# First attention's output transposed by DMA, second attention's maxima as biases of eight exponentials

## The chip, the cores and the metric

The kernel runs on one core of a Trainium2 chip. The metric is device time in microseconds for one execution. Besides it a profile of one execution is used: its span, what each engine did when, and the clock that TensorE was granted (1.00 is its upper level, 2.4 GHz; 0.50 its lower, 1.2 GHz).

## What is computed

128 sequences of 128 tokens go through one embedding, one windowed attention and one attention block with two L2 norms:

```python
h = weight[token_ids]                                   # 128 x 128 tokens, 256 wide
x = layernorm(h)
q, k, v = x @ Wq + bq, x @ Wk + bk, x @ Wv + bv         # 16 heads of 64
scores = q k^T / sqrt(64), masked to j <= i and j >= i - 64
h = h + softmax(scores) v @ Wo + bo
x2 = layernorm(h)
q, k, v = x2 @ Wq2, x2 @ Wk2, x2 @ Wv2                  # 16 heads of 16
z = softmax(q k^T / sqrt(256)) v @ Wo2
h = h + gelu(l2norm(l2norm(z) @ Wff))
```

All products are in full precision: each factor is split into a high and a low half of 16 bits, and three of the four products of halves are summed.

## The kernel before

Four sequences (a group) are worked on at a time, and one round of the main loop is cut into eight steps (`STEPS`). The table `AT` gives for every kind of job the step in which its n-th piece is done, counted from the round of its group; a number over 7 lies in a later round, so that pieces of four groups are in work at once. In a step each engine runs its share of the same list in the same order: `FIRST` before the scores of the first attention and `SECOND` behind them, each with one list for even and one for odd steps. So the order on every engine is fixed when the program is built, and semaphores alone hold the engines together.

A step of TensorE (`iteration` at L868) is: the rough scores from which the maxima are taken (`for_max`), the jobs of `FIRST`, the exact transposed scores of the first attention (`scores`), the scores of the second (`scores2`), the first attention's maxima added in (L828), the jobs of `SECOND`, and last `less_max2` (L864), which subtracts the second attention's maxima in PSUM by two matmuls. The jobs are `k`, `q`, `v` (products of 512 columns), `xT` and `x2T` (transposes of the normed input), `pv` (probabilities times v, two halves per step), `o` (four transposes of the attention's output, L776), `wo`, `qk2`, `v2`, `z` (second attention's product) and `wf`. Their results go round four PSUM banks (`RG`, one after the other); a job waits until the last user of its bank has been emptied (`done`). The first attention's scores have two banks of their own (`AB`), the second's two (`EF`).

A result is emptied by ScalarE, which rounds it to the high half (`taken`, L463), and by VectorE, which subtracts that and leaves the low half (`rest`, L580). For `pv` VectorE alone takes the reciprocal of the sums (L617) and writes the scaled output to `o_f` (L619); TensorE transposes it (L776), ScalarE and VectorE split it (L485, L609) at the end of their lists, behind `v`. VectorE also takes the maxima of both attentions (L678, L693), the sums of the second (L656) and the layer norms. ScalarE takes all exponentials: for the first attention L547, for the second one pass of 1024 columns at the start of the next step (`exp2`, L512), which waits for `less_max2`. GpSimd masks and splits the first exponentials (L367 to L381), gathers the table's rows, takes the powers of -1/2 and adds residuals. SP issues the DMA: token numbers, the transposes of `qk2` (L309), the store of the output (L314) and a copy of `h2` (L321) on which the next `wo` of the first piece waits.

Of the kernel before, what the change touches and what calls it, by code (L numbers as in the profile page):

```python
# [15 lines left out]
STEPS = 8  # L16
# [3 lines left out]
def tower_kernel(nc, tok, table, wq, bq, wk, bk, wv, bv, wo, bo, wq2, wk2, wv2, wo2, wff, out):  # L20
# [40 lines left out]
    FIRST = [["x2T", "k", "wo"], ["qk2", "k", "xT", "wf"]]  # L61
    SECOND = [["z", "pv", "q", "v", "o"], ["v2", "pv", "q", "v", "o"]]
# [16 lines left out]
    STEADY = [job for s in range(STEPS) for part in range(2) for job in jobs(s, SPAN, part)]  # L79
    BANK = {(kind, n): p % 4 for p, (kind, _, n) in enumerate(STEADY)}  # L80
    LOOP = (3, NG - 1)

    def before_on_bank(it, kind, d, n):
# [3 lines left out]
                for k, dd, m in jobs(s, live_in(now - i), part)]  # L87
# [8 lines left out]
    with ctx:  # L96
# [54 lines left out]
        o_f = sb("o_f", [P, 2, 4, HD], F32)  # L151
# [7 lines left out]
        neg_max2 = sb("neg_max2", [P, 2, 2, 4], BF16)  # L159
# [75 lines left out]
        o_r = sem("o_r")  # L235
        qk2_in = [sem(f"qk2_in{b}") for b in range(2)]
        qk2_zero = sem("qk2_zero")
        s2_ps = sem("s2_ps")
        s2_less = sem("s2_less")
# [6 lines left out]
        made = {kind: sem(f"made_{kind}") for kind in AT if kind not in ("sm", "s2")}  # L246
# [20 lines left out]
        def iterations(nc_engine, body):  # L267
            for it in range(-1, NG + 2):
                body(it, live_in(it))

# [4 lines left out]
        def _(sp):  # L275
# [15 lines left out]
            def iteration(it, live):  # L291
                for s in range(STEPS):
# [5 lines left out]
                    if s == 2 and 0 in live:  # L298
# [12 lines left out]
                    if s == 5 and 2 in live:  # L311
# [3 lines left out]
                    if s == 5 and 1 in live:  # L315
# [12 lines left out]
        def _(pool):  # L328
# [31 lines left out]
            def iteration(it, live):  # L360
                for s in range(STEPS):
# [31 lines left out]
                    if s == 1 and -1 in live:  # L393
# [4 lines left out]
                        nc.gpsimd.tensor_tensor(shift[:, 0, :], mv[:, 0, :, 0], rstd[:, 0, :], ALU.mult).then_inc(ln1_sh, 1)  # L398
                    for d, t in at("wo", s, live):
# [4 lines left out]
                        nc.gpsimd.tensor_tensor(shift[:, 1, t:t + 1], mv[:, 1, t, 0:1], rstd[:, 1, t:t + 1],  # L404
                                                ALU.mult).then_inc(ln2_sh, 1)
                    if s == 3 and 2 in live:
# [18 lines left out]
                    if s == 4 and 0 in live:  # L425
# [7 lines left out]
                    if s == 5 and 2 in live:  # L433
# [4 lines left out]
                    if s == 5 and 0 in live:  # L438
                        pool.wait_ge(gathered2, count(it, 16 * T, 0, 16 * T))
                        nc.gpsimd.tensor_tensor(res1[:], res1[:], c_all[:].unsqueeze(1).broadcast_to([P, T, D]),  # L440
                                                ALU.add).then_inc(res1_ok, 1)
# [6 lines left out]
        def _(act):  # L448
# [14 lines left out]
            def taken(it, kind, d, n):  # L463
                act.wait_ge(made[kind], count(it, PER[kind], d, n + 1))
# [14 lines left out]
                elif kind == "v":  # L479
                    e, t = n // T, n % T  # L480
                    nc.scalar.activation(v_hi[:, t, e * 8:(e + 1) * 8, 0:HD], b.rearrange("p (h d) -> p h d", d=HD),  # L481
                                         ACT.Copy).then_inc(high[kind], 1)
                elif kind == "o":
                    e, t = n // T, n % T
                    nc.scalar.activation(oT_hi[:, t, e * C4:(e + 1) * C4].rearrange("p c n -> p (c n)"), b,  # L485
# [440 lines left out]
```

## Time and profile before

| | |
|---|---|
| median of 3 runs | 3072.68 us (3070.48 to 3076.77) |
| the profiled execution | 3075.16 us |
| its span in the profile | 3073.4 us |
| mean granted clock of TensorE | 0.989 |
| busy: PE, DVE, ACT, POOL | 95%, 78%, 59%, 62% |

PE is TensorE's matmul side, DVE is VectorE, ACT ScalarE, POOL GpSimd. A busy time is the union of an engine's instructions. Neighbouring instructions of one engine overlap at their ends, so the distance from start to start is shorter than the mean duration; where a chain is followed, starts are used. Matmuls are pipelined: one of 512 columns is listed with 0.38 us, while the next begins 0.216 us later. The table of stretches gives, for each stretch of the span, its length, each engine's busy time with the number of instructions, the granted clock, the share of the DMA engines and their rate. In a timeline a line is a start, a duration, the engine, the source line, the operation, what it writes from what, and in brackets the idle time before it with what ended it.

### The profile page before, as it was taken

The numbers are of one execution on the slowest core, as the hardware profiler recorded it, in microseconds if no ns is written. First come the engines' busy times: TensorE is split into PE (matmuls) and PEld (weight loads), VectorE is DVE, ScalarE is ACT, GpSimd is POOL, SyncE is SP. The second block draws the span as 40 slices with busy tenths as digits, with TensorE's granted clock in tenths as the row PEclk, the third lists the DMA queues.
The fourth block names the chain that finished last, engine by engine and source line by source line (L and its number), as shares of the span: only waits on it lengthen the run. The fifth ranks groups of instructions, "written<-read, shape, count | busy, mean of one in ns | idle before, by whom it ended". The sixth has DMA issues, their size and how long they took to land. (4 is left out here: it accounts for less than half of the span.)

```text
span 3073.4 us, 90311 instructions
## 1 busy us (share of the span) xinstructions
PE 2920.9 (95%) x37582; PEld 1872.8 (61%) x37582; DVE 2386.8 (78%) x4621; ACT 1815.7 (59%) x3340; POOL 1895.2 (62%) x1913
## 2 busy tenths in 40 slices
PE   3999999999999999999999999999999999999985
PEld 1566666666666666666666666666666666666652
DVE  3678888788888788778788888778787887887774
ACT  2456655666655666655666655666665666665644
POOL 2666666666666666566666666666666666656651
PEclk8999999999999999999999999999999999999997
DMA  2021122212212212212221222221212222212212
GB/s 86 15 43 50 36 50 50 53 47 50 40 46 50 56 46 47 43 43 50 57 45 48 43 43 50 57 48 45 44 42 50 57 50 43 46 39 50 50 43 49
DMA packets 315992, 145.68 MB, mean 47 GB/s; under 512 B 283841, under 2 KB 302530, under 8 KB 315586
## 3 DMA queue, kind: packets, MB, share of 16 engines
q1 hardware_dynamic: 303298, 106.34, 16.4%
q0 software_dynamic: 12288, 33.57, 3.8%
q8 instruction: 299, 4.90, 0.7%
q14 instruction: 107, 0.88, 0.1%
HBM read 39.20 MB, written 16.78 MB: 18 GB/s over the span
## 5 line engine op out<-in xcount | busy, mean ns | idle before, releaser
L381 POOL TENSOR_TENSOR e_lo<-e_f,e_hi 128x1024 f16<-128x1024 f32 x256 | 545.0, 2129 | 21.9
L547 ACT ACTIVATE e_f<-scores 128x1024 f32<-128x1024 f32 x256 | 262.7, 1026 | 284.4 <-PE scores L828 270.2
L367 POOL TENSOR_SCALAR_AFFINE_SELECT e_f<-e_f 128x1024 f32<-128x1024 f32 x256 | 281.5, 1100 | 199.9 <-ACT e_f L547 199.2
L478 ACT ACTIVATE q_hi<-ring,bias_qk 128x512 f16<-128x512 f32 x256 | 175.9, 687 | 385.9 <-PE ring L712 385.9
L712 PE MATMUL ring<-xT_hi,w_hi 128*128 128x512 f16 x1024 | 389.6, 380 | 7.2 <-DVE oT_lo L609 5.0
L712 PE MATMUL ring<-xT_lo,w_hi 128*128 128x512 f16 x1024 | 389.1, 380 | 0.0
L712 PE MATMUL ring<-xT_hi,w_lo 128*128 128x512 f16 x1024 | 388.9, 380 | 0.0
L656 DVE TENSOR_REDUCE sum<-f 128x8 f32<-128x1024 f32 x256 | 309.3, 1208 | 4.8 <-ACT f L512 4.8
L693 DVE TENSOR_REDUCE neg_max<-scores 128x8 bf16<-128x1024 f32 x256 | 310.9, 1214 | 2.4 <-PE scores L856 2.0
L678 DVE TENSOR_REDUCE neg_max<-scores 128x8 bf16<-128x1024 f32 x256 | 310.7, 1214 | 1.0 <-PE scores L820 1.0
L599 DVE SCALAR_TENSOR_TENSOR q_lo<-ring,bias_qk,q_hi 128x512 f16<-128x512 f32 x256 | 191.6, 748 | 149.6 <-ACT q_hi L478 149.4
L378 POOL CAST e_hi<-e_f 128x1024 f16<-128x1024 f32 x256 | 265.3, 1036 | 50.7 <-POOL e_f L372 50.7
L712 PE MATMUL ring<-wo_hi,oT_lo 128*128 128x256 f16 x1024 | 279.1, 273 | 0.0
L712 PE MATMUL ring<-wo_hi,oT_hi 128*128 128x256 f16 x1024 | 279.1, 273 | 0.0
L712 PE MATMUL ring<-wo_lo,oT_hi 128*128 128x256 f16 x1024 | 279.1, 273 | 0.0
L401 POOL TENSOR_TENSOR rstd<-rstd,pow_half 128x1 f32<-128x1 f32 x128 | 71.7, 560 | 323.8 <-DVE rstd L637 323.8
L599 DVE SCALAR_TENSOR_TENSOR k_lo<-ring,bias_qk,k_hi 128x512 f16<-128x512 f32 x256 | 192.2, 751 | 100.8 <-ACT k_hi L478 100.4
L512 ACT ACTIVATE f<-scores 128x1024 f32<-128x1024 f32 x256 | 263.2, 1028 | 11.0 <-PE scores L864 5.5
L478 ACT ACTIVATE k_hi<-ring,bias_qk 128x512 f16<-128x512 f32 x256 | 175.9, 687 | 153.3 <-PE ring L712 153.3
L604 DVE TENSOR_TENSOR v_lo<-ring,v_hi 128x512 f16<-128x512 f32 x256 | 176.5, 690 | 102.1 <-ACT v_hi L481 102.1
L712 PE MATMUL ring<-v_hi,e_hi 128*128 128x66 f16 x2048 | 216.7, 195 | 32.9 <-issue 32.7
L481 ACT ACTIVATE v_hi<-ring 128x512 f16<-128x512 f32 x256 | 152.8, 597 | 155.4 <-PE ring L712 155.4
(151 smaller groups left out, 8619.6 us busy)
## 6 DMA issues: line engine op xcount, KB each, us to landing
h<-h SPq DMA_DIRECT2D x32, 512.0 KB, 3.5
out_dram<-y SPq DMA_DIRECT2D x32, 512.0 KB, 2.8
rows<-in_L_tok_weight_dram,idx POOLq DMA_INDIRECT x128
res<-in_L_tok_weight_dram,idx POOLq DMA_INDIRECT x128, 2.8
qk2T<-qk SPq DMA_TRANSPOSE x128, 4.3
q_hi<-in_L_attn_Wq_dram SPq DMA_DIRECT2D x1, 1024.0 KB
q_lo<-in_L_attn_Wk_dram SPq DMA_DIRECT2D x1, 1024.0 KB
k_hi<-in_L_attn_Wv_dram SPq DMA_DIRECT2D x1, 1024.0 KB
```

The source lines that it names most:

```text
L367: nc.gpsimd.affine_select(out=ef, in_=ef, compare_op=ALU.is_ge, fill=0.0, base=0, pattern=[[0, 2 * C4], [1, P]], channel_multiplier=-1).th ...
L378: nc.gpsimd.tensor_copy(e_hi[:, w % 2].rearrange("p b c n -> p (b c n)"), e_f[:, w % 2].rearrange("p b c n -> p (b c n)")).then_inc(e_h, 1)
L381: nc.gpsimd.tensor_tensor(e_lo[:, w % 2].rearrange("p b c n -> p (b c n)"), e_f[:, w % 2].rearrange("p b c n -> p (b c n)"), e_hi[:, w % 2 ...
L478: nc.scalar.activation(hi[:, n], b, ACT.Identity, bias=bias_qk[:, w, n:n + 1]).then_inc(high[kind], 1)
L512: nc.scalar.activation(f[:, t % 2, c].rearrange("p (b m) n -> p b (m n)", b=2), EF[:], ACT.Exp, scale=SCALE2).then_inc(f_exp, 2)
L547: nc.scalar.activation(e_f[:, w % 2].rearrange("p b c n -> p b (c n)"), AB[:], ACT.Exp, scale=SCALE1).then_inc(e_exp, 1)
L599: nc.vector.scalar_tensor_tensor(out=lo[:, n], in0=b, scalar=bias_qk[:, w, n:n + 1], in1=hi[:, n], op0=ALU.add, op1=ALU.subtract).then_inc ...
L604: nc.vector.tensor_tensor(v_lo[:, t, hs, 0:HD], b.rearrange("p (h d) -> p h d", d=HD), v_hi[:, t, hs, 0:HD], ALU.subtract).then_inc(done[k ...
L656: nc.vector.tensor_reduce(out=sum2[:, t % 2, c * 8:(c + 1) * 8], in_=f[:, t % 2, c], op=ALU.add, axis=AX.X).then_inc(f_sum, 1)
L678: nc.vector.tensor_reduce(out=neg_max[:, w % 2], in_=AB[:].rearrange("p b (c n) -> p b c n", c=C4), op=ALU.max, axis=AX.X, negate=True).th ...
L693: nc.vector.tensor_reduce(out=neg_max2[:, v % 2], in_=EF[:].rearrange("p b (c n) -> p b c n", c=4), op=ALU.max, axis=AX.X, negate=True).th ...
L712: ins = MM(dst, x, w, start=n == 0, stop=n == 3 * len(a) - 1, skip_group_check=True)
```

## The change

The output of the first attention is no longer transposed by TensorE. VectorE takes the reciprocals of both halves of `pv` in one instruction and scales them in place in PSUM, in two neighbouring banks; ScalarE rounds the result to `o_hi` and VectorE subtracts to `o_lo`; both banks are free then. SP transposes the two by DMA into `oT_hi` and `oT_lo`, for which the next step's place in its list is used. `wo` waits for these transfers; it and all that follows it moves a step later (`wo` itself to steps 7, 9, 11 and 12), and with it the parity of the lists. `o` stands ahead of `q` and `v` in the lists now, and is no job of TensorE. The banks of the ring are dealt out so that `pv` gets two neighbours.

In the second attention TensorE subtracts no maxima. VectorE scales the negative maxima to `bias2`, and ScalarE takes eight exponentials of 128 columns (one per head), each with its head's bias: heads 0 to 3 ahead of `v` in the same step, heads 4 to 7 at the start of the next. GpSimd forms the negative shifts of the layer norms with one `tensor_scalar` per piece, so that VectorE's sign flips go, and adds the residual constant piece by piece over four steps.

```diff
-          "s2": [10 + v for v in range(W)],
+          "s2": [11 + v for v in range(W)],
 ...
-          "wo": [6 + 2 * t for t in range(T)],
-          "x2T": [8 + 2 * t for t in range(T)],
-          "qk2": [9 + 2 * t for t in range(T)],
-          "v2": [9 + 2 * t for t in range(T)],
-          "z": [12 + 2 * t for t in range(T)],
-          "wf": [13 + 2 * t for t in range(T)],
+          "res1": [6 + t for t in range(T)],
+          "wo": [7, 9, 11, 12],
+          "x2T": [9 + 2 * t for t in range(T)],
+          "qk2": [10 + 2 * t for t in range(T)],
+          "v2": [10 + 2 * t for t in range(T)],
+          "z": [13 + 2 * t for t in range(T)],
+          "wf": [14 + 2 * t for t in range(T)],
 ...
-    FIRST = [["x2T", "k", "wo"], ["qk2", "k", "xT", "wf"]]
-    SECOND = [["z", "pv", "q", "v", "o"], ["v2", "pv", "q", "v", "o"]]
+    FIRST = [["qk2", "k", "wo", "wf"], ["x2T", "k", "xT", "wo"]]
+    SECOND = [["v2", "pv", "o", "q", "v"], ["z", "pv", "o", "q", "v"]]
 ...
-    BANK = {(kind, n): p % 4 for p, (kind, _, n) in enumerate(STEADY)}
+    BANK, used = {}, [0, 1, 2, 3]
+    for p, (kind, _, n) in enumerate(STEADY):
+        if kind == "pv" and n % 2 == 1:
+            b = BANK[kind, n - 1] + 1
+        elif kind == "pv":
+            b = min(range(3), key=lambda x: max(used[x:x + 2]))
+        else:
+            b = used.index(min(used))
+        BANK[kind, n], used[b] = b, p + 4
 ...  SP, behind the transposes of qk2
+                    for d, w in before(s, live, "sm"):
+                        e, t = w // T, w % T
+                        cs = slice(e * C4, (e + 1) * C4)
+                        sp.wait_ge(done["pv"], count(it, 2 * W, d, 2 * w + 2))
+                        sp.sem_inc(sp_past, 1)
+                        ge(sp, made["wo"], count(it, T, d, t + 1 - T))
+                        sp.sem_inc(sp_past, 1)
+                        sp.dma_start_transpose(oT_hi[:, t, cs], o_hi[:].rearrange("p a g d -> p (a g d)")
+                                               ).then_inc(oT_in[t], 16)
+                        sp.dma_start_transpose(oT_lo[:, t, cs], o_lo[:].rearrange("p a g d -> p (a g d)")
+                                               ).then_inc(oT_in[t], 16)
-                    if s == 5 and 2 in live:
+                    if s == 6 and 2 in live:
                         ge(sp, out_sum, count(it, 1, 2, 1))
 ...  ScalarE
+                if kind == "o":
+                    e, t = n // T, n % T
+                    act.wait_ge(o_f, count(it, W, d, n + 1))
+                    ge(act, oT_in[(t - 1) % T], 64 * (it - d) + 32 * (e + (t > 0)))
+                    nc.scalar.activation(o_hi[:], values(n)[0], ACT.Copy).then_inc(high[kind], 1)
+                    return
 ...
-            def exp2(it, d, v):
+            def exp2(it, d, v, some):
-                act.wait_ge(s2_less, count(it, W, d, v + 1))
+                act.wait_ge(m2_ok, count(it, W, d, v + 1))
                 ge(act, made["z"], count(it, T, d, t - 1))
-                nc.scalar.activation(f[:, t % 2, c].rearrange("p (b m) n -> p b (m n)", b=2), EF[:], ACT.Exp,
-                                     scale=SCALE2).then_inc(f_exp, 2)
+                for h in some:
+                    ins = nc.scalar.activation(f[:, t % 2, c, h], EF[:, h // 4, h % 4 * P:(h % 4 + 1) * P], ACT.Exp,
+                                               scale=SCALE2, bias=bias2[:, h:h + 1])
+                ins.then_inc(f_exp, 1)
 ...
-                        exp2(it, d, v)
+                        exp2(it, d, v, range(4, 8))
 ...
                     for kind, d, n in jobs(s, live, 1):
+                        if kind == "v":
+                            for dd, v in at("s2", s, live):
+                                exp2(it, dd, v, range(0, 4))
                         if kind != "pv":
                             taken(it, kind, d, n)
 ...  VectorE
                 elif kind == "o":
-                    nc.vector.tensor_tensor(oT_lo[:, t, cs].rearrange("p c n -> p (c n)"), b,
-                                            oT_hi[:, t, cs].rearrange("p c n -> p (c n)"),
-                                            ALU.subtract).then_inc(done[kind], 1)
+                    nc.vector.tensor_tensor(o_lo[:], values(n)[0], o_hi[:], ALU.subtract).then_inc(done["pv"], 2)
                 elif kind == "pv":
-                    nc.vector.reciprocal(rsum[:, n % 2], pv[:, :, HD]).then_inc(o_r, 1)
-                    dve.wait_ge(o_r, count(it, 2 * W, d, n + 1))
-                    nc.vector.tensor_tensor(o_f[:, n % 2], pv[:, :, 0:HD],
-                                            rsum[:, n % 2].unsqueeze(2).broadcast_to([P, 4, HD]),
-                                            ALU.mult).then_inc(done[kind], 1)
+                    if n % 2 == 0:
+                        return
+                    pv, total = values(n // 2)
+                    nc.vector.reciprocal(rsum[:], total).then_inc(o_r, 1)
+                    dve.wait_ge(o_r, count(it, W, d, n // 2 + 1))
+                    nc.vector.tensor_tensor(pv, pv, rsum[:].unsqueeze(3).broadcast_to([P, 2, 4, HD]),
+                                            ALU.mult).then_inc(o_f, 1)
 ...
-                        nc.vector.tensor_reduce(out=neg_max2[:, v % 2], in_=EF[:].rearrange("p b (c n) -> p b c n", c=4),
-                                                op=ALU.max, axis=AX.X, negate=True).then_inc(m2_ok, 1)
+                        nc.vector.tensor_reduce(out=neg_max2[:].rearrange("p (b c) -> p b c", b=2),
+                                                in_=EF[:].rearrange("p b (c n) -> p b c n", c=4),
+                                                op=ALU.max, axis=AX.X, negate=True).then_inc(m2_raw, 1)
+                        dve.wait_ge(m2_raw, count(it, W, d, v + 1))
+                        ge(dve, f_exp, count(it, 2 * W, d, 2 * v))
+                        nc.vector.tensor_scalar(bias2[:], neg_max2[:], SCALE2, None, ALU.mult).then_inc(m2_ok, 1)
 ...  TensorE
-                elif kind == "o":
-                    pe.wait_ge(done["pv"], count(it, 2 * W, d, 2 * n + 2))
-                    of = o_f[:].rearrange("p a g d -> p (a g d)")
-                    for c in range(C4):
-                        ins = TR(b[:, c * P:(c + 1) * P], of[:, c * P:(c + 1) * P], ident[:])
                 elif kind == "wo":
-                    pe.wait_ge(done["o"], count(it, W, d, T + n + 1))
+                    pe.wait_ge(oT_in[n], 64 * (it - d + 1))
 ...
-                    for d, v in second:
-                        less_max2(it, d, v)
```

## Rows read from the trace of the kernel before

**Rows 1.** Table of stretches: one round, one step, two stretches of the drain.

```profile
core 0: us, PE busy (x) PEld busy (x) DVE busy (x) ACT busy (x) POOL busy (x), PEclk, DMA share, GB/s
1403.20:1494.92 91.72, 90.23 (x1178) 58.10 (x1178) 74.01 (x145) 56.30 (x105) 58.92 (x60) 1.00 0.20 48
1414.62:1425.39 10.77, 10.77 (x127) 6.35 (x127) 7.96 (x13) 7.25 (x16) 4.87 (x4) 1.00 0.27 51
2950.00:2954.00 4.00, 3.96 (x22) 1.86 (x23) 1.92 (x2) 1.62 (x2) 3.33 (x4) 0.57 0.34 98
2993.00:2994.00 1.00, 1.00 (x6) 0.48 (x5) 0.57 (x1) 1.00 (x2) 0.00 (x0) 1.00 0.00 0
```

**Rows 2.** TensorE's timeline: the ends of two steps, and wo in one.

```profile
1505.37 0.60 PE L776 MATMUL ring<-ident,o_f 128*128 128x128 f32 x4
1505.81 0.60 PE L864 MATMUL scores<-neg_max,ident_b 128*128 128x512 bf16 x2
1506.34 0.39 PE L815 MATMUL scores<-ident_h,band 64*128 64x256 bf16 x4
...
1519.62 0.27 PE L712 MATMUL ring<-wo_hi,oT_hi 128*128 128x256 f16 x1
...
1522.34 0.29 PE L828 MATMUL scores<-ident_b,neg_max 64*128 64x64 bf16 x8
```

**Rows 3.** VectorE's timeline over two steps.

```profile
1520.54 0.75 DVE L599 SCALAR_TENSOR_TENSOR k_lo<-ring,bias_qk,k_hi 128x512 f16<-128x512 f32 x1 [0.82 <-ACT k_hi L478]
1521.21 1.21 DVE L656 TENSOR_REDUCE sum<-f 128x8 f32<-128x1024 f32 x1
...
1523.15 0.42 DVE L628 SCALAR_TENSOR_TENSOR h<-ring,res 128x256 f32<-128x256 f32 x1
...
1524.53 1.21 DVE L693 TENSOR_REDUCE neg_max<-scores 128x8 bf16<-128x1024 f32 x1
1525.66 0.41 DVE L595 TENSOR_TENSOR zT_lo<-ring,zT_hi 128x256 f16<-128x256 f32 x1
1525.99 0.17 DVE L617 RECIPROCAL rsum<-ring 128x4 f32<-128x4 f32 x1
1526.19 0.42 DVE L619 TENSOR_TENSOR o_f<-ring,rsum 128x256 f32<-128x256 f32 x1
...
1528.79 0.69 DVE L604 TENSOR_TENSOR v_lo<-ring,v_hi 128x512 f16<-128x512 f32 x1 [0.45 <-ACT v_hi L481]
...
1534.79 1.39 DVE L644 BATCH_NORM_STATS2 st<-rows 128x6 f32<-128x256 f32 x4
...
1536.89 1.22 DVE L693 TENSOR_REDUCE neg_max<-scores 128x8 bf16<-128x1024 f32 x1
```

**Rows 4.** ScalarE's timeline: passes with and without a bias, and gelu.

```profile
1461.23 1.02 ACT L512 ACTIVATE f<-scores 128x1024 f32<-128x1024 f32 x1
1462.14 0.60 ACT L492 ACTIVATE qk<-ring 128x512 f16<-128x512 f32 x1
1462.61 0.61 ACT L494 ACTIVATE qk<-ring 128x512 f16<-128x512 f32 x1
1463.39 0.69 ACT L478 ACTIVATE k_hi<-ring,bias_qk 128x512 f16<-128x512 f32 x1 [0.17 <-PE ring L712]
1463.98 1.07 ACT L467 ACTIVATE xT_hi<-ring 128x512 f16<-128x512 f32 x2
...
1476.00 1.71 ACT L542 ACTIVATE y<-z,inv 128x256 f32<-128x256 f32 x4
1477.73 1.28 ACT L547 ACT_TABLE_LOAD   x1
```

**Rows 5.** TensorE's timeline: two long waits in the drain.

```profile
2950.05 0.73 PE L776 MATMUL ring<-ident,o_f 128*128 128x128 f32 x4 [2.11 <-DVE o_f L619]
...
2992.13 0.63 PE L776 MATMUL ring<-ident,o_f 128*128 128x128 f32 x4 [2.01 <-DVE o_f L619]
```

**Rows 6.** DMA issues of SP: size and time from issue to landing.

```profile
h<-h SPq DMA_DIRECT2D x32, 512.0 KB, 3.5
...
qk2T<-qk SPq DMA_TRANSPOSE x128, 4.3
```

More of the change, by code:

```diff
@@ L77, in live_in, with banked @@
         return [d for d in SPAN if 0 <= it - d < NG]
-    STEADY = [job for s in range(STEPS) for part in range(2) for job in jobs(s, SPAN, part)]
-    BANK = {(kind, n): p % 4 for p, (kind, _, n) in enumerate(STEADY)}
+    def banked(s, live, part):
+        return [job for job in jobs(s, live, part) if job[0] != "o"]
+    STEADY = [job for s in range(STEPS) for part in range(2) for job in banked(s, SPAN, part)]
+    BANK, used = {}, [0, 1, 2, 3]
[7 more added lines that the diff above has]
+        BANK[kind, n], used[b] = b, p + 4
     LOOP = (3, NG - 1)
@@ L86, in before_on_bank @@
         runs = [(now - i, k, dd, m) for i in (1, 0) for s in range(STEPS) for part in range(2)
-                for k, dd, m in jobs(s, live_in(now - i), part)]
+                for k, dd, m in banked(s, live_in(now - i), part)]
         here = runs.index((now, kind, d, n))
@@ L158, in tower_kernel @@
         v2 = sb("v2", [P, 2, D], F32)
[L159 removed]
+        neg_max2 = sb("neg_max2", [P, 8], F32)
+        bias2 = sb("bias2", [P, 8], F32)
         f = sb("f", [P, 2, 2, 8, P], F32)
@@ L235, in tower_kernel @@
         o_r = sem("o_r")
+        o_f = sem("o_f")
+        oT_in = [sem(f"oT_in{t}") for t in range(T)]
         qk2_in = [sem(f"qk2_in{b}") for b in range(2)]
@@ L244, in tower_kernel @@
         v2n_ok = sem("v2n_ok")
-        made = {kind: sem(f"made_{kind}") for kind in AT if kind not in ("sm", "s2")}
+        made = {kind: sem(f"made_{kind}") for kind in AT if kind not in ("sm", "s2", "res1", "o")}
         high = {kind: sem(f"high_{kind}") for kind in ("x2T", "qk2", "k", "q", "v", "o", "z", "xT")}
@@ L269, in iterations, with values @@
                 body(it, live_in(it))
+        def values(w):
+            b = BANK["pv", 2 * w]
+            pv = RG[:, b:b + 2, 0:4 * VW].rearrange("p b (g d) -> p b g d", d=VW)
+            return pv[:, :, :, 0:HD], pv[:, :, :, HD]
         block = ctx.enter_context(nc.Block())
@@ L397, in iteration @@
                         pool.wait_ge(ln1_rs, count(it, 1, -1, 1))
-                        nc.gpsimd.tensor_tensor(shift[:, 0, :], mv[:, 0, :, 0], rstd[:, 0, :], ALU.mult).then_inc(ln1_sh, 1)
+                        for t in range(T):
+                            sh = nc.gpsimd.tensor_scalar(shift[:, 0, t:t + 1], mv[:, 0, t, 0:1], rstd[:, 0, t:t + 1],
+                                                         -1.0, ALU.mult, ALU.mult)
+                        sh.then_inc(ln1_sh, 1)
                     for d, t in at("wo", s, live):
@@ L437, in iteration @@
                         nc.gpsimd.tensor_tensor(y[:], y[:], h3[:], ALU.add).then_inc(out_sum, 1)
[L438 to L441, printed above, removed]
+                    for d, t in at("res1", s, live):
+                        pool.wait_ge(gathered2, count(it, 16 * T, d, 16 * T))
+                        nc.gpsimd.tensor_tensor(res1[:, t], res1[:, t], c_all[:], ALU.add).then_inc(res1_ok, 1)
             pool.wait_ge(w_bias, 5)
@@ L536, in iteration @@
                         normed(it, -1, 1)
-                    if s == 4 and 2 in live:
+                    if s == 5 and 2 in live:
                         act.wait_ge(nrm, count(it, 7, 2, 7))
@@ L549, in iteration @@
                     for kind, d, n in jobs(s, live, 1):
+                        if kind == "v":
+                            for dd, v in at("s2", s, live):
+                                exp2(it, dd, v, range(0, 4))
                         if kind != "pv":
                             taken(it, kind, d, n)
+                    if "v" not in [kind for kind, _, _ in jobs(s, live, 1)]:
+                        for d, v in at("s2", s, live):
+                            exp2(it, d, v, range(0, 4))
                     if s == 2 and -1 in live:
@@ L580, in rest @@
             def rest(it, kind, d, n):
-                b = RG[:, BANK[kind, n]]
+                b = RG[:, BANK[kind, n]] if kind != "o" else None
                 if kind in high:
@@ L872, in iteration @@
                         for_max(it, d, w)
-                    for kind, d, n in jobs(s, live, 0):
+                    for kind, d, n in banked(s, live, 0):
                         job(it, kind, d, n)
```

41 lines of the change are left out of this document (13 added, 28 removed).

## Prediction

> **What bounds the kernel now.** The table of stretches comes first. One steady round of the eight steps lasts 91.72 us, TensorE is busy for 90.23 of it at clock 1.00, VectorE for 74.01, GpSimd for 58.92 and ScalarE for 56.30 [rows 1]. Thirty-two such rounds make 2935 of the 3073.4 us span, so the round is what to price. Then TensorE's own timeline: matmul follows matmul, and only waits of under a microsecond are left. So TensorE is the bound, and work taken from it counts in full until another engine's chain ends last. The reader is to see in the VectorE and ScalarE timelines [rows 3, 4] not their busy shares but how their instructions hand over to each other, because the change puts more of these handovers in a row.
>
> **What leaves TensorE.** Per step the transposes of the output take from 1505.37 to 1505.81 and the subtraction of the maxima from there to 1506.34: 0.44 + 0.53 = 0.97 us [rows 2]. Eight steps give 7.76 us, a round of 83.96; over 32 rounds 248 us. The profiled execution is 3075.2 us, so 2827 if nothing else came last. A step with qk2, k, wf and v2 goes from 10.77 to 9.80 us [rows 1, 2].
>
> **What VectorE gains and pays.** A product of the attention output with 1/sum is 0.42 us for 256 columns, twice per step; a pass of 512 columns, v's low half, is 0.69 [rows 3]. The new one writes PSUM in place, which no row shows; between 0.60 and 0.85 (twice the old one) I take 0.69, as for the other 512 columns. One reciprocal of two goes (0.20 with its wait, 1525.99 to 1526.19 [rows 3]). The bias multiply adds a wait on the engine's own maximum: reduction 1.21, self-wait 0.04 as between the reciprocal's end and the product, then a tenth to the next start (an estimate), so 1.35 in place of 1.13 (1524.53 to 1525.66 [rows 3]). The sign flips of the two norms move to GpSimd, some 0.07 each (an estimate: half of a small pass). VectorE stays near 72 of busy time; what counts are its waits.
>
> **What ScalarE pays.** One exponential of 1024 columns (1.02 us [rows 4]) becomes eight of 128 with a bias read from SBUF. No row shows this form. A 512-column pass with such a bias lets the next begin 0.59 later (1463.39 to 1463.98); without it 0.47 [rows 4]. The slope is (1.02 - 0.60)/512 = 0.82 ns a column, so 384 columns fewer give 0.27 us each. Lower end 0.16 (0.47 - 0.32, the bias free); upper end 0.43 (four 256-column gelus in 1.71, [rows 4]). I take 0.27, the nearest form in source and bias. Four cost 1.08, eight 2.16 where 0.91 stood (1461.23 to 1462.14 [rows 4]).
>
> **The new chain.** The transposes are no longer TensorE's; the output's halves are made by ScalarE and VectorE in turn while two of the four ring banks are held. I follow one step from the start R of the reciprocal. Product ended R+0.90; ScalarE, now waiting for it, starts the high half at 0.93. Queued behind that wait are q (0.48 later), four exponentials (0.60 later), and v (1.08 later): v begins at 3.09, ends 3.68. VectorE idles 0.62 for the high half and 0.89 before v's low half (3.71), and begins the next step's first maxima at 4.32. Here the exponentials stand in the path, where the old order had nothing between q and v but waiting for TensorE.
> In a step with x2T, wo and z VectorE then does: maxima 1.13, x2T 0.33, k 0.67, the sums with reciprocal and scaled values 1.94 (1521.21 to 1523.15), wo with its norm 1.38 - 0.07, second maxima and bias 1.35, z 0.33 [rows 3]. Next R at 4.32 + 7.06 = 11.38.
> In a step with qk2 the remaining four exponentials stand before the copies of qk2: v gives way at 3.59, exponentials 1.08, copies 0.47 + 0.61 and a handover 0.03 to 5.78; low halves of qk2 0.60 and k 0.67, sums 1.13, second maxima 1.35: 9.53.
> The eight steps: 3 x 9.53 = 28.6 (steps 0, 2, 6). Step 7: 11.38. Step 1 has the first norm as well, 1534.79 to 1536.89 = 2.10 less 0.08 [rows 3]: 13.40. Step 3 has two xT halves (1.22), and x2T stands behind two norm passes (some 0.98) and four exponentials on ScalarE: 3.59 + 0.98 + 1.08 + 0.43 = 6.08, where VectorE is ready at 5.45, so 0.6 more: 13.2. Step 4 has qk2, k, wo and wf: the chain gives 9.53 + 1.31 = 10.84, but TensorE's own work is 9.80 + 2.72 (1519.62 to 1522.34, [rows 2]) = 12.5; it enters ahead, and I take 11.75 between them. Step 5 has no wo, but its z copy stands behind gelu with a table load on either side, 1.28 + 1.71 + 1.28 = 4.3 [rows 4], and ScalarE gets there at about 6.1 (3.59 + 1.08, then x2T, k and a norm pass): gelu to 10.4, the first exponentials 0.9, the z copy 0.4, so 11.7, where VectorE would be ready at 9.7. 2.0 late: 12.05. Sum 90.4 us. That is longer than TensorE's 83.96, so **this chain, not TensorE, is last next**, and 91.72 - 90.4 = 1.3 us a round is left of the 7.76.
>
> **TensorE's waits and its clock.** TensorE then idles some 6 us a round, mostly in steps 1, 3 and 5 in pieces of 1 to 2 us. In the drain a wait of 2.11 us [rows 5] was followed by a granted clock that was 0.57 in the mean of the 4 us from 2950, so partly at the lower level of 1.2 GHz; after one of 2.01 us [rows 5] it was 1.00 at 2993 [rows 1]. So such waits may or may not cost. A fall like the first takes 4 x (1 - 0.57) = 1.7 us of TensorE's work; in the chain above TensorE's second scores are ready 0.7 to 1.7 us before VectorE takes them in all steps but step 4, so 0 to 1.0 is left, in the middle 0.55. Three places could fall each round; I take one, 0.5 us a round.
>
> **Queues and added waits.** SP gains 16 transposes a round. The old ones (128 x 2048 halves) land after 4.3 us [rows 6]; the new ones hold a quarter of that each, are issued some 2.4 us after R, and are in place long before their product with wo more than a step later, and before the high half is overwritten a step later: nothing. But SP's wait for the sixth output of step 6 now stands before the store and the copy of h2, which lands 3.5 us after its issue [rows 6]; VectorE's wo in step 7 waits for that copy. By the chain it lands about 6 us into step 7 and is wanted at 6.5: nothing now, up to 1 us a round if the two transposes take longer. GpSimd's residual add comes in four pieces and four small products replace one; it has 33 us a round free [rows 1]: nothing. Moving later work by a step adds one step to the drain, between 0 and 10.77 us [rows 1]: 5.
>
> **Sum.** Of the 32 rounds 31 carry both attentions in full. 3075 - 31 x 1.3 + 31 x 0.5 + 5 = 3055 on the profiled execution; the median of the runs is 2.5 lower, so **3053 us**.
>
> **Rivals.**
> *TensorE stays the bound.* If the handovers overlap better than I follow them, the round tends to 83.96: 2827, or 2930 for half of it. For: VectorE's busy time is only 74 of 91.72 [rows 1]. Against: the chain has no free order, ScalarE takes v only after the exponentials. Chance 0.12.
> *The short exponentials cost more.* Four gelus in 1.71 with the last some 0.50 long start 0.40 apart [rows 4]; less 128 columns 0.30. Some 44 of the 64 lie on the chain (eight in steps 0, 2, 3 and 6, four in steps 1, 5 and 7), so 0.03 more gives 1.3 us a round and the gain is gone at 0.30; at 0.33 it is 3135, at 0.30 3094. Chance 0.20, slower. The Trainium skill, "ScalarE: Activation LUTs", section "What ACT_TABLE_LOAD costs", says a pass with a pointer bias takes 280 ns plus 0.833 ns a column and that neighbours overlap by 93 ns. By that the pass would be 0.294 us, an estimate, and the sum would be about 3086; the trace's pass of 512 columns, 0.69 [rows 4], is 0.02 under that rule.
> *The clock falls every round in all three places.* 1.65 us a round instead of 0.5: 3089. For: the longest pieces are about as long as the one that cost [rows 5]. Against: an equal one did not. Chance 0.13, slower; it decides from two falls a round on.
> *The copy of h2, or a change without effect.* Copy late by 0.7 us a round: 3075. Chance 0.10.
>
> **How the numbers follow.** The forecast has 0.45, the rivals 0.12, 0.20, 0.13 and 0.10 in their order. Exponentials 0.22 apart (44 x 0.05 = 2.2) and a product of 0.60 (8 x 0.09 = 0.7) would take 2.9 us a round off, 90 in all: 2963. Exponentials 0.32 apart add 2.2, 68 in all: 3121, and some clock with it 3130. What lies below, most of the first rival, is 0.1; a little is left out above: 2960 to 3130. A measurement of this kernel tells about 0.2%, 6 us, from no change. Faster gets 0.52 (most of the forecast and the first rival), same 0.11, slower 0.37. Both signs hold much, so the forecast's own range stands beside it: 3010 to 3095.
>
> **What would show it.** Right: steady TensorE busy near 84 per round with waits for the scaled values of z, for ring banks and for the low halves, VectorE's idle before v's low half released by ScalarE, in every step; a bias exponential every 0.27 us; TensorE's clock under 1.00 in some windows. Wrong: a round near 84 with a dense TensorE (first rival), exponentials 0.30 or more apart, or VectorE's wo in step 7 waiting for a DMA. The prediction fails most easily in the interval of the exponentials and in the order in which VectorE reaches the second maxima.

## The result and the profile after

The changed kernel takes **3231.15 us** (median, 3229.44 to 3236.66) where the kernel before takes 3073.03: 1.0517 of its time, 95% interval 1.0498 to 1.0535. It was predicted at 3053, in a range of 2960 to 3130, so sign and range were both missed.

The table of stretches over one steady round, from TensorE's start of step 2 to the next, is to be set against [rows 1]:

```profile
core 0: us, PE busy (x) PEld busy (x) DVE busy (x) ACT busy (x) POOL busy (x), PEclk, DMA share, GB/s
1416.43:1513.51 97.08, 84.50 (x1129) 52.84 (x1129) 75.40 (x131) 63.79 (x162) 60.49 (x66) 1.00 0.31 67
```

TensorE's busy time fell by 5.73 (90.23 to 84.50), and yet the round grew from 91.72 to 97.08, by 5.36. This round is a little longer than most: between the reciprocals of the 33rd and the 225th step (434.42 to 2641.44 before, 450.09 to 2767.27 after) lie 24 rounds of 91.96 and 96.55 in the mean. That is 4.59 a round or 142 us over 31 rounds. The other 16 of the 158 us lie in the drain. These are the last reciprocals of the first attention, in spans of 3073.4 before and 3234.9 after, so 82.1 are left behind the first and 97.9 behind the second:

```profile
2991.36 0.17 DVE L617 RECIPROCAL rsum<-ring 128x4 f32<-128x4 f32 x1
```

```profile
3137.03 0.21 DVE L664 RECIPROCAL rsum<-ring 128x8 f32<-128x8 f32 x1
```

So TensorE is no longer the bound, at its upper clock in the round shown, and the question is which chain is. VectorE's timeline from one reciprocal on, with ScalarE's beside it, is to be set against [rows 3, 4]:

```profile
1424.30 0.21 DVE L664 RECIPROCAL rsum<-ring 128x8 f32<-128x8 f32 x1
1424.55 0.70 DVE L666 TENSOR_TENSOR ring<-ring,rsum 128x512 f32<-128x512 f32 x1
1425.98 0.69 DVE L656 TENSOR_TENSOR o_lo<-ring,o_hi 128x512 f16<-128x512 f32 x1 [0.73 <-ACT o_hi L507]
1426.59 0.74 DVE L648 SCALAR_TENSOR_TENSOR q_lo<-ring,bias_qk,q_hi 128x512 f16<-128x512 f32 x1
1428.01 0.69 DVE L653 TENSOR_TENSOR v_lo<-ring,v_hi 128x512 f16<-128x512 f32 x1 [0.67 <-ACT v_hi L526]
1428.61 1.22 DVE L722 TENSOR_REDUCE neg_max<-scores 128x8 bf16<-128x1024 f32 x1
```

```profile
1425.28 0.60 ACT L507 ACTIVATE o_hi<-ring 128x512 f16<-128x512 f32 x1
1425.78 0.68 ACT L523 ACTIVATE q_hi<-ring,bias_qk 128x512 f16<-128x512 f32 x1
1426.34 1.14 ACT L554 ACTIVATE f<-scores,bias 128x128 f32<-128x128 f32 x4
1427.34 0.63 ACT L526 ACTIVATE v_hi<-ring 128x512 f16<-128x512 f32 x1
```

These are the predicted times almost to the digit: v's low half 3.71 after the reciprocal, the next maxima 4.31 after it. What lies between reciprocals is longer in some steps only. Steps are named here by the reciprocal that ends them, and the starts of L664 are read off the timeline (the last column is the run no_bias_copy_q_sooner below):

| step | predicted | after | three edits |
|---|---|---|---|
| 0 | 9.53 | 10.64 | 9.37 |
| 1 | 13.40 | 13.53 | 14.98 |
| 2 | 9.53 | 9.41 | 9.35 |
| 3 | 13.2 | 14.08 | 13.16 |
| 4 | 11.75 | 13.17 | 11.99 |
| 5 | 12.05 | 12.04 | 12.04 |
| 6 | 9.53 | 10.00 | 10.06 |
| 7 | 11.38 | 14.21 | 11.16 |
| sum | 90.4 | 97.1 | 92.1 |

Steps 1, 2 and 5 are right; 0, 3, 4, 6 and 7 hold the 6.7 us. In step 7 VectorE's timeline shows its residual sum (L674) waiting. `issue` says that the profile names nothing that it waited for; the sum needs the copy of h2 from SP, whose timeline shows when that was issued:

```profile
1481.54 0.49 DVE L710 TENSOR_TENSOR v2n<-v,rsum 128x128 f32<-128x128 f32 x2
1484.41 0.43 DVE L674 SCALAR_TENSOR_TENSOR h<-ring,res 128x256 f32<-128x256 f32 x1 [2.37 <-issue]
```

```profile
1476.10 1.19 SPq L343 DMA_TRANSPOSE oT_hi<-o_hi  x1
1477.34 1.27 SPq L345 DMA_TRANSPOSE oT_lo<-o_lo  x1
1478.73 0.50 SPq L350 DMA_DIRECT2D out_dram<-y  x1
1479.42 1.65 SPq L357 DMA_DIRECT2D h<-h  x1
```

The copy of h2 is issued 3.3 us behind the first transpose. In steps 0 and 4 TensorE's timeline has a wait at its first matmul, and in steps 3 and 6 the pass that makes the bias (L741) is several times its usual length. Here two of these passes are set against GpSimd's timeline:

```profile
1441.45 0.39 PE L857 MATMUL scores<-ident_h,band 64*128 64x256 bf16 x4 [1.46 <-DVE q_lo L648]
```

```profile
1422.98 1.21 DVE L736 TENSOR_REDUCE neg_max<-scores 128x8 f32<-128x1024 f32 x1
1424.22 0.17 DVE L741 TENSOR_SCALAR bias<-neg_max 128x8 f32<-128x8 f32 x1
...
1437.23 0.91 DVE L741 TENSOR_SCALAR bias<-neg_max 128x8 f32<-128x8 f32 x1
...
1472.92 0.76 DVE L741 TENSOR_SCALAR bias<-neg_max 128x8 f32<-128x8 f32 x1
```

```profile
1437.01 1.10 POOL L403 TENSOR_SCALAR_AFFINE_SELECT e_f<-e_f 128x1024 f32<-128x1024 f32 x1
...
1472.57 1.09 POOL L403 TENSOR_SCALAR_AFFINE_SELECT e_f<-e_f 128x1024 f32<-128x1024 f32 x1 [0.18 <-ACT e_f L590]
```

The long passes end at 1438.14 and 1473.68, the GpSimd instructions that ran beside them at 1438.11 and 1473.66. It is so over the whole span: of the 256 passes 110 took more than 0.23 us, and every one of them began while a GpSimd instruction ran and ended within 0.04 us of that instruction's end. Of the 104 that began with GpSimd idle none took more than 0.18. Twelve were short although a GpSimd instruction ran on past them, ten of these beside the gather of the table's rows. Over the whole span the list of waits and the groups by line give the sizes (waits: us in total, times, longest; groups: us, mean ns):

```profile
DVE o_lo L656 <- ACT o_hi L507: 188.4, 256, 1.1
DVE v_lo L653 <- ACT v_hi L526: 167.1, 248, 1.6
...
PE scores L857 <- DVE q_lo L648: 90.8, 64, 1.9
...
DVE h L674 <- issue: 56.1, 30, 5.3
```

```profile
L741 DVE TENSOR_SCALAR bias<-neg_max 128x8 f32<-128x8 f32 x256 | 97.2, 380 | 8.7
```

### The profile page after: what moved, and what is told of

Same layout as the page of the kernel before. It is cut to its first block and busy times, and to the rows that moved or that the text cites. A ratio compares the mean times of both kernels' runs of the same rounds, so it can differ in the third digit from the quotient of the medians.

```text
span 3234.9 us, 90672 instructions
## 1 busy us (share of the span) xinstructions
PE 2758.5 (85%) x36038; PEld 1725.7 (53%) x36038; DVE 2428.4 (75%) x4205; ACT 2059.6 (64%) x5132; POOL 1943.9 (60%) x2105
## 5 line engine op out<-in xcount | busy, mean ns | idle before, releaser
L554 ACT ACTIVATE f<-scores,bias 128x128 f32<-128x128 f32 x2048 | 593.5, 402 | 9.9 <-DVE bias L741 9.9
L507 ACT ACTIVATE o_hi<-ring 128x512 f16<-128x512 f32 x256 | 152.8, 597 | 536.0 <-DVE ring L666 532.6
L736 DVE TENSOR_REDUCE neg_max<-scores 128x8 f32<-128x1024 f32 x256 | 311.4, 1216 | 31.6 <-PE scores L898 31.6
L656 DVE TENSOR_TENSOR o_lo<-ring,o_hi 128x512 f16<-128x512 f32 x256 | 177.0, 692 | 188.4 <-ACT o_hi L507 188.4
L722 DVE TENSOR_REDUCE neg_max<-scores 128x8 bf16<-128x1024 f32 x256 | 310.8, 1214 | 0.0
L653 DVE TENSOR_TENSOR v_lo<-ring,v_hi 128x512 f16<-128x512 f32 x256 | 177.0, 692 | 168.0 <-ACT v_hi L526 167.1
L759 PE MATMUL ring<-w_hi,xT_hi 128*128 128x512 f16 x512 | 196.1, 383 | 112.9 <-DVE zT_lo L644 112.8
L759 PE MATMUL ring<-v_hi,e_hi 128*128 128x66 f16 x2048 | 223.7, 197 | 7.7 <-issue 7.5
L759 PE MATMUL ring<-v_lo,e_hi 128*128 128x66 f16 x2048 | 222.9, 195 | 0.0
L839 PE MATMUL ring<-f,v2n 128*32 128x128 f32 x4096 | 152.6, 293 | 80.9 <-DVE v2n L710 78.6
```

The source lines that it names most:

```text
L507: nc.scalar.activation(o_hi[:], values(n)[0], ACT.Copy).then_inc(high[kind], 1)
L554: ins = nc.scalar.activation(f[:, t % 2, c, h], EF[:, h // 4, h % 4 * P:(h % 4 + 1) * P], ACT.Exp, scale=SCALE2, bias=bias2[:, h:h + 1])
L653: nc.vector.tensor_tensor(v_lo[:, t, hs, 0:HD], b.rearrange("p (h d) -> p h d", d=HD), v_hi[:, t, hs, 0:HD], ALU.subtract).then_inc(done[k ...
L656: nc.vector.tensor_tensor(o_lo[:], values(n)[0], o_hi[:], ALU.subtract).then_inc(done["pv"], 2)
L722: nc.vector.tensor_reduce(out=neg_max[:, w % 2], in_=AB[:].rearrange("p b (c n) -> p b c n", c=C4), op=ALU.max, axis=AX.X, negate=True).th ...
L736: nc.vector.tensor_reduce(out=neg_max2[:].rearrange("p (b c) -> p b c", b=2), in_=EF[:].rearrange("p b (c n) -> p b c n", c=4), op=ALU.max ...
```

## The experiments

Times are medians; an interval is that of the ratio to the kernel before. Where nothing else is said an edit is made to the changed kernel, at 3231.

**The two halves of the change apart.** First the exponentials alone, on the kernel before:

```diff
-    exp2: one pass of 1024 columns;  less_max2 on TensorE
+    exp2: eight passes with bias2, four ahead of v, four in the next step;  bias pass
```

> The kernel before with the second half of the change alone: eight exponentials with bias, no subtraction on TensorE; the first attention's output is still transposed by TensorE and nothing moves by a step. Theory A (the added time is in the DMA half: its handovers between VectorE and ScalarE, its transposes ahead of the copy of h2): about 3020 us (2950 to 3090), TensorE 4.2 us a round less busy and part of it gained. Rival B (the exponentials in front of v, and the pass that makes the bias, are the cost): 3130 or more, with most of the 158 us here.

3091.13, 1.0063 (1.0046 to 1.0079). Then the DMA half alone:

```diff
-    exp2: eight passes with bias2;  bias pass
+    exp2: one pass of 1024 columns at the step's start;  less_max2 on TensorE
```

> The changed kernel with the first half of the change alone: output transposed by DMA and everything later moved by a step, but one exponential of 1024 columns a step and the maxima subtracted by TensorE as before. Theory A: 3145 us (3110 to 3200); VectorE's wait for the output's high half (0.73 a step) and for the copy of h2 (1.9 a round) stay, its wait of 0.67 for v's high half goes, since no exponential stands before v. Rival B: about 3030 or less.

3165.59, 1.0307 (1.0289 to 1.0324). So the larger part, 94 us, is the DMA half (the small jobs moved to GpSimd are in it), but the exponentials are no gain either (+19), and together they cost 45 us more than the two alone. As expected of the DMA half, its wait for the output's high half (188.6) and that for the copy (42.7) stay, and that for v's high half is nearly gone (4.6). The exponentials alone came out 1 us above the range of theory A, whose middle was 71 too low. About half of that, 34, is the bias pass (exp_only_nobias below is without it); there its mean is even longer:

```profile
L706 DVE TENSOR_SCALAR bias<-neg_max 128x8 f32<-128x8 f32 x256 | 131.6, 514 | 8.7
```

**The copy of h2 first.**

```diff
     for d, w in before(s, live, "sm"):      # the two transposes
-    if s == 6: store y; copy h2 to h3       # behind them
+    (both moved ahead of the loop)
```

> The changed kernel with SP's store of the result and copy of h2 in step 6 put ahead of that step's two transposes of the output, so the copy is issued some 3 us earlier. Theory A (in step 7 VectorE's residual sum waits 1.9 us a round for this copy, and that wait is on the chain that sets the round): 3165 us (3150 to 3190), 60 to 75 us less than the changed kernel. Rival B (something else is ready just behind it): within 10 us of 3231.

3176.49, 1.0342 (1.0325 to 1.0359): 55 us less, and L674 no longer waits for the copy, by its row among the groups:

```profile
L674 DVE SCALAR_TENSOR_TENSOR h<-ring,res 128x256 f32<-128x256 f32 x128 | 53.7, 419 | 7.4 <-PE ring L759 6.6
```

The wait was on the chain.

**The bias pass, and what in it.**

```diff
-  tensor_scalar(bias2, neg_max2, SCALE2, mult);  exp(scale=SCALE2, bias=bias2)
+  exp(bias=neg_max2);  qk2_highs, qk2_lows scaled by SCALE2 ** 0.5 when PSUM is emptied
```

> The changed kernel without the pass that multiplies the eight maxima: the scale of 2 to the -16 goes half and half into the copies of q and k of the second attention (their low halves become two passes of 256 columns in place of one of 512), and the exponentials read the maxima themselves as bias. Theory A (the pass is 0.38 us in the mean where 0.17 is its shortest, because it ends with a GpSimd instruction that was running; all of it on the chain): 8 x (0.08 + 0.2) = 2.2 us a round less, 3160 us (3150 to 3185). Rival B (hidden behind TensorE in most steps): 3215 or more.

3153.91, 1.0268 (1.0251 to 1.0285): 77 us less. Then a pass of the same eight numbers put back in another form:

```diff
+  tensor_reduce(bias2, neg_max2.unsqueeze(2), max)     # copies; exp reads bias2
```

> The kernel of the run no_bias_pass with a pass put back in the old place: the same eight numbers, read and written in SBUF, self-wait included, but as a reduction over one element each instead of a multiplication by a constant. Theory A (the long bias passes are a multiplication waiting for a GpSimd instruction to end, not work): every such pass takes its shortest time, 0.2 us or less, whatever GpSimd does, and costs the 0.11 us a step of pass and self-wait: 3180 us (3165 to 3200), and 45 of the 77 us do not come back. Rival B (any pass of VectorE there is stretched, or the 77 us were the pass and its self-wait): passes of 0.5 to 0.9 us again, 3215 or more.

3186.22, 1.0375 (1.0357 to 1.0392). Its row among the groups:

```profile
L745 DVE TENSOR_REDUCE bias<-neg_max 128x8 f32<-128x8 f32 x256 | 41.3, 161 | 8.7
```

Every one of the 256 took 0.16. So 32 us are the pass and its self-wait, and 45 go with the form alone, the multiplication that stands still beside GpSimd; GpSimd has the same work in both. The changed kernel lacks the split low halves of qk2 that these two runs have, so the 45 are net of their cost.

**Where ScalarE does the four exponentials, and where q stands.** Behind v instead of ahead of it:

```diff
     for kind, d, n in jobs(s, live, 1):
-        if kind == "v": exp2(it, dd, v, range(0, 4))
         if kind != "pv": taken(it, kind, d, n)
+    exp2(it, d, v, range(0, 4))
```

> The changed kernel with the first four exponentials of each step behind v's high half on ScalarE instead of ahead of it. Theory A (the exponentials delay v, and VectorE's wait of 0.67 for v's high half, 167 us in all, is on the chain; in two of eight steps TensorE's wait for q's low half is last anyway): 3110 us (3070 to 3150). Rival B (the four exponentials are wanted as soon as before, by the sums or by the copies of qk2 behind them, so the wait only moves): 3200 or more.

3281.71, 1.0674 (1.0656 to 1.0692): slower by 51 us than the changed kernel. Theory A fell. The wait for v went (6.7 us left), and stood again one job later:

```profile
DVE qk L654 <- ACT qk L535: 161.5, 128, 4.0
DVE x2T_lo L640 <- ACT x2T_hi L516: 91.7, 125, 2.5
```

In the changed kernel these two are 76.5 and 23.2, so the three waits together hardly changed (267 to 260). The reading that fits is that ScalarE's row from the output's high half to the next step's copies is one chain, and reordering within it only chooses who waits; it is argued from these waits and not shown by a run of its own. Why it came out worse and not equal isn't settled; TensorE's wait for the scaled values of z grew from 78.6 to 115.4. Next, q ahead of `pv` on TensorE, with its low half in VectorE's first gap:

```diff
-    SECOND = [["v2", "pv", "o", "q", "v"], ["z", "pv", "o", "q", "v"]]
+    SECOND = [["v2", "q", "pv", "o", "v"], ["z", "q", "pv", "o", "v"]]    # VectorE: z, pv, q, o, v
```

> The changed kernel with q's product ahead of the product of weights and values on TensorE, q's high half ahead of the output's on ScalarE, and q's low half between the product with 1/sum and the output's low half on VectorE, so that it fills VectorE's wait of 0.73 for the output's high half. Theory A: v's low half starts 0.47 earlier after the reciprocal in each step and the first maxima of steps 0 and 4 no longer wait for q: 3130 us (3080 to 3190). Rival B (the weighted values come 1.3 us later on TensorE, and VectorE waits for them instead): 3230 or more.

3277.33, 1.066 (1.0642 to 1.0679): rival B, with the row that names it (32.5 us in the changed kernel):

```profile
DVE rsum L664 <- PE ring L759: 208.7, 170, 3.2
```

Both reorderings together gave no more:

> Both of the reorderings together. Theory A: VectorE goes from the reciprocal to v's low half without a wait, 1.5 us a step earlier; that is 12 a round, more than lies between 97.1 and TensorE's own 84, so TensorE and its waits are last: 3010 us (2940 to 3080). Rival B (the rest of the chain holds the round): 3100 or more.

3277.86, 1.0675 (1.0653 to 1.0697). With the copy first and no bias pass on top:

> Both reorderings, the copy of h2 ahead of the transposes and no bias pass. Theory A: some 4 us a round on top where VectorE is last: 2930 us (2870 to 3000), faster than the kernel before. Rival B (TensorE's waits for ring banks and for q hold it, so the parts do not add): 3010 or more.

3160.61, 1.0286 (1.0269 to 1.0303): the two real costs were given back (117 us), the expectation of 2930 rested on the fallen theory. By the reading of v_first the exponentials must leave the row. Ahead of the output's high half ScalarE idles (533 us in all in the list of waits, for the product):

```diff
-        if kind == "v": exp2(it, dd, v, range(0, 4))
+        if kind == "o": exp2(it, dd, v, range(0, 4))
```

> The changed kernel with the first four exponentials of each step ahead of the output's high half on ScalarE, where it stood idle for the product (2.3 us in 228 steps). Theory C (after v_first: between the product and the copies of the next step ScalarE does one row of work, the length of which counts and not its order; these 1.1 us leave that row only where ScalarE idles before it, in the odd steps): v's wait of 0.67 goes and nothing moves behind it, 3 to 5 us a round, 3110 us (3070 to 3170). Rival B (in the even steps the output's high half comes up to 1 us later and gives it back): 3205 or more.

3210.4, 1.0455 (1.0438 to 1.0473): 21 us less, which is what rival B gave (3205 or more) and not the 121 of theory C. The wait for v went, but in step 2, where ScalarE has passes of the first norm as well, VectorE's wait for the output's high half grew from 0.73 to 1.60, and the copies of qk2 waited for TensorE instead (112.0 us, from 31.9). Making that handover shorter did more:

```diff
-    mult(pv, pv, rsum);  o_hi[:] = pv;  o_lo[:] = pv - o_hi           # 512 columns each
+    for g in range(2): the same for [:, g]                            # 256 columns each
```

> The changed kernel with the product with 1/sum, the output's high half and its low half in two passes of 256 columns each, so that ScalarE starts on the first while VectorE does the second: the wait of 0.73 a step shrinks to about 0.1, for some 0.1 us of extra passes. Theory A (this handover is on the chain in all steps but 0 and 4): 3120 us (3080 to 3170). Rival B (the wait only moves to v, whose high half stands behind the four exponentials): 3215 or more.

3188.97, 1.0376 (1.0359 to 1.0394): 42 us less, between the ranges of theory A and rival B and not half of the 111 expected. In the list of waits the one for the output's high half falls from 188.4, and that for v's rises from 167.1:

```profile
DVE v_lo L661 <- ACT v_hi L528: 192.0, 255, 1.0
...
DVE o_lo L637 <- ACT o_hi L509: 52.4, 256, 0.5
```

**Steps 0 and 4.**

```diff
-  "q": [c - 4 for c in range(HC)],
+  "q": [c - 5 for c in range(HC)],      # and the first maxima wait for k as well
```

> The changed kernel with the projection q one step earlier (its first chunk in step 3), so that in steps 0 and 4 the first maxima on TensorE no longer wait 1.46 us for q's low half. Theory D (this wait, 91 us in 64 steps, is what made steps 0 and 4 longer than the chain of the prediction: 10.64 and 13.17 where 9.53 and 11.75 stood): 3160 us (3145 to 3190). Rival B (TensorE's own work in these steps is last, or VectorE reaches the reciprocal no sooner): 3210 or more.

3188.91, 1.038 (1.0362 to 1.0397): 42 us less. In one round step 0 fell to 9.43 and step 4 to 11.96, 2.4 together, but step 1 grew to 15.09 (in the mean of 24 rounds to 14.62, from 13.59). The next run makes the three edits at once and shows what lengthens step 1:

> The changed kernel with three edits together: no bias pass, the copy of h2 ahead of the transposes, q one step earlier. Theory D (these three are the terms that the prediction had at nothing or too small, and the rest of its chain stands at some 90.4 us a round): 3045 us (3015 to 3085), near the predicted 3053. Rival B (a fourth thing holds the round): 3100 or more.

3064.58, 0.9973 (0.9963 to 0.9983); 77 + 55 + 42 = 174 alone, 167 together. That it lies 12 us from the prediction is in part luck: the prediction holds a bias pass at 0.22 a step, and this run has none. With the plain pass put back (32 us by bias_reduce) it would be some 3097, an estimate. Its steps stand in the table above; steps 0, 2 and 7 lie 0.16 to 0.22 below the prediction. Step 6 is 0.5 above it in this round, but 9.54 in the mean of 24. Step 1 is off by 1.6 (1.15 in that mean), and there VectorE's two short products for the scaled values of z (0.49 as a rule) outlast a GpSimd subtraction that began before them:

```profile
1432.30 2.27 DVE L712 TENSOR_TENSOR v2n<-v,rsum 128x128 f32<-128x128 f32 x2
```

```profile
1432.10 2.12 POOL L416 TENSOR_TENSOR e_lo<-e_f,e_hi 128x1024 f16<-128x1024 f32 x1
```

**Versions that beat the kernel before.** The exponentials' half on the kernel before, without the bias pass:

> The kernel before with the exponentials' half of the change, the bias pass left out as in no_bias_pass. Theory A (the pass, 0.8 to 1.0 us long in half of the steps there, is what turned TensorE's 4.2 us a round into a loss of 0.6): 3015 us (2980 to 3050), faster than the kernel before. Rival B (TensorE's waits for v's low half, behind the exponentials, hold it): 3065 or more.

3057.21, 0.995 (0.9933 to 0.9967): a gain, though about a quarter of the 57 us expected and between the ranges of theory A and rival B, with 168.6 us of waiting for v's high half left in the list of waits. With the first four exponentials ahead of q's high half, where ScalarE waited 385.9 us for TensorE in the kernel before:

> The kernel before with the exponentials' half alone, no bias pass, and the first four exponentials ahead of q's high half on ScalarE instead of ahead of v's. Theory C (VectorE waits 0.7 a step for v's high half behind the exponentials; ahead of q they lie in ScalarE's idle time for TensorE): 3030 us (3000 to 3050). Rival B (they delay q's high half as much): 3057 or more.

3028.31, 0.9859 (0.9843 to 0.9876), as theory C had it. And on the changed kernel, exponentials early, output in halves, copy first and no bias pass:

> The changed kernel with all that is expected to help: the four exponentials ahead of the output's high half, the output in two halves, the copy of h2 ahead of the transposes, no bias pass. Theory A/C: 8 to 10 us a round less, then TensorE's waits for ring banks are last: 2960 us (2900 to 3030), faster than the kernel before. Rival B: 3070 or more.

3062.46, 0.9967 (0.9955 to 0.998), between the ranges of the theories, so 2960 was too low. TensorE's wait for q was still in steps 0 and 4; without it:

> The kernel of the run best with q one step earlier. Theory D: steps 0 and 4 give up to 1 us each on top, 3020 us (2985 to 3050). Rival B (TensorE's chain of maxima, scores and values is last in these steps): 3055 or more.

3020.27, 0.983 (0.9814 to 0.9847), the fastest here, 211 us less than the changed kernel. A round of it is 89.66 long, with TensorE busy for 83.67:

```profile
1393.79:1483.45 89.66, 83.67 (x1131) 53.02 (x1129) 75.41 (x145) 65.30 (x169) 60.50 (x66) 1.00 0.34 72
```

So the change can pay, once five waits that it brought are shorter or gone. Most of the gain comes without the DMA half, though: exp_only_early is at 3028, 8 us above. Against it the mean of 24 rounds is 0.5 shorter here (89.87 to 90.33), and the stretch behind the last reciprocal 10 longer (96.6 to 86.1). No run has q a step earlier without the DMA half, so it is not shown that the transposes themselves pay.

## Why the prediction was wrong

**What bounds:** right. The VectorE and ScalarE chain, not TensorE, is last. **What leaves TensorE:** the 84.50 us busy lie near the "near 84" of the forecast by luck. It took 7.76 from the length of the round, 91.72; from the busy time, 90.23, only 5.73 went. Why less went isn't settled, and with TensorE no longer last it did not decide.

**The chain from reciprocal to first maxima:** its order was right, and its length to 0.01 us. That hundredth is luck, since errors cancel: VectorE waits 0.73 for the output's high half (0.62 taken) and 0.67 for v's (0.89 taken). The product in PSUM took 0.70 (0.69 taken). Four exponentials run from 1426.34 to 1427.34, 0.25 apart where 0.27 was taken, so the rival of dearer exponentials fell. By the Trainium skill, "ScalarE: Activation LUTs", section "What ACT_TABLE_LOAD costs", one reckons 0.294 for them, an estimate from 280 ns plus 0.833 ns a column less an overlap of 93 ns; the trace has them closer.

**The bias pass: the first step that failed.** The prediction took 1.35 from the start of the second maxima to the next start, in place of 1.13: 0.22 a step, some 56 us in all. For the pass alone that is enough. Beside an idle GpSimd it is 1.32 (1422.98 to 1424.30), and as a reduction it measured 32 us in all. What the prediction lacked is that this form stands still beside most GpSimd instructions: 45 us. It had looked at VectorE's queue and at what waits for it, and gave GpSimd "nothing" because it has time to spare; what mattered is what GpSimd is doing at that moment. The Trainium skill, "SBUF — State Buffer", section "Who interferes with whom", states such a rule: a multiplication by a constant from SBUF to SBUF may take the ports shared with GpSimd, exclusively and in order of arrival, a reduction never does, and a product of two SBUF inputs contends when GpSimd reads SBUF. The runs agree: up to 1.03 (0.91 in the rows) and 0.16 for the first two, 2.27 for the third.

**The copy of h2: the second.** The right place was named, at up to 1 us and a chance of 0.10, and VectorE's wo in step 7 waiting for a DMA was among its signs of being wrong; the wait measured 1.87 a round in the mean of 30. The prediction does not say from when it counts. Counted from TensorE's start of step 7 at 1475.35, the copy was wanted at 6.7 in the trace (1482.04; 6.5 was predicted), so that was right. "About 6 us into step 7" for its landing became 8.5: the two transposes and the store hold SP for 1.19, 1.27 and 0.50, which puts its issue at 1479.42, and the DMA table of this round has it landing 4.4 later (3.5 in [rows 6]); VectorE starts 0.6 behind that, at 1484.41:

```profile
h<-h SPq DMA_DIRECT2D x1, 512.0 KB, 4.4
```

Of the 56 us, 55 came back.

**Steps 0 and 4: the third.** For step 4 a value was taken between VectorE's chain and TensorE's work, and step 0 was followed on VectorE alone. The change puts `o` ahead of `q` in the shared list, so q's low half ends 3.0 us after the reciprocal, and in these two steps TensorE's first instruction waits for it. The prediction followed the moved job `o` and not `q`, which it pushed back: 2.5 us a round in the table, but only 42 us when taken away alone, since step 1 grew then.

**The drain: too small.** Moving later work by a step was put at 5 us, between 0 and 10.77; the stretch behind the last reciprocal grew by 16. In exp_only, where nothing moves, it is 88.8, and in dma_only 93.8, against 82.1 before: both halves lengthen it.

**Clock, queues.** The granted clock was 1.00 in the round shown and 0.98 in the 97 us from 1320; no run isolates the 0.5 us a round that was taken for it. The transposes themselves land in time, 2.4 us after their issue.

So the bound and the order of the chain were right, and the gain of 1.3 us a round was too thin for what was left out: of the 178 us between forecast and result the drain has 11 and the rounds some 167. Three waits put at nothing or too low make up the error of the rounds: the bias pass beside GpSimd, the copy of h2, and q's low half. With all three away the round falls from 97.1 to 92.1 (96.55 to 91.18 in the mean). Most of what is then left over the predicted 90.4 stands in step 1, where products met GpSimd. That the sum comes so near is helped, as said above, by a run without any bias pass.

## What to carry over

Follow not only the job that is moved but each that it pushes back in a shared list or queue, to its first reader: a DMA transpose costs its queue the time of its issue, over 1 us here. A small VectorE pass on a chain is priced by what GpSimd does beside it, and here its form decided that. Before an instruction is moved to shorten a wait, ask whether its engine's row is one chain. Here moving work within the row did not help, and moving it into idle time ahead of the row did.

## What the hardware showed unexpectedly

A multiplication of 128x8 numbers from SBUF to SBUF took between 0.17 and 1.03 us; the long ones ended with the GpSimd instruction that ran when they began. A reduction that writes the same eight numbers took 0.16 each time. Two products of 128x128 with both inputs in SBUF took 2.27 together instead of 0.49. GpSimd's own instructions were not longer for it (1.10 and 1.09 for the mask).
